# One activation per head, with bias and accumulated sum, in place of subtraction, exponential and sum

**Profiler page.** How to read it: one execution, slowest core, us unless ns; L and a number is a source line. 1 busy time by engine, 2 the same in 40 slices (tenths; PEclk the granted TensorE clock), 3 DMA queues, 4 the chain that set the end, 5 groups by cost and what they waited for, 6 DMA issues and landing times.

```text
span 489.4 us, 7341 instructions; the slowest of 8 cores (481.9 to 489.4 us)
## 1 busy us (share of the span) xinstructions
PE 431.3 (88%) x2574; PEld 328.1 (67%) x2574; DVE 373.2 (76%) x859; ACT 214.7 (44%) x384; POOL 204.1 (42%) x255
## 2 busy tenths in 40 slices
PE   4697989897599876979876989999999999999884
PEld 4476767575388654569655757887788877776653
DVE  5657788999776899676899977897876535568975
ACT  1554453543555332565443422423254475554340
POOL 8008665565430753540665600030000218778630
PEclk9988998999799999789998999999999999999998
DMA  5461100510000007400000001700000000000010
GB/s 151 119 142 46 64 1 1 105 37 1 1 1 1 0 1 207 116 1 1 0 2 0 0 1 41 198 1 1 2 0 1 0 1 0 3 1 0 2 53 33
DMA packets 26868, 16.39 MB, mean 33 GB/s; under 512 B 12984, under 2 KB 26064, under 8 KB 26832
## 3 DMA queue, kind: packets, MB, share of 16 engines
q1 hardware_dynamic: 26832, 15.93, 12.1%
HBM read 14.87 MB, written 1.06 MB: 33 GB/s over the span
## 4 chain that ended last, share of the span: by engine, by line
PE 46%; DVE 33%; SPq 5%; issue 5%; POOL 4%; ACT 4%; DMA 2%; DVEq 0%; POOLq 0%
PE pair_ps L638 6%; PE prT_ps L835 5%; PE proj_ps L638 5%; PE scores_ps L835 5%; PE y_ps L710 4%; PE pair_ps L692 4%; DVE den L1694 4%; DVE rs_a L1437 4%; PE pair_ps L864 3%; PE scores_ps L666 3%; PE y_ps L864 3%; DVE y_sb L1569 3%; DVE X L1597 3%; DVE rs_a L1436 3%; DVE sc L1674 2%
## 5 line engine op out<-in xcount | busy, mean ns | idle before, releaser
L1333 POOL TENSOR_TENSOR sc<-sc,mx 128x520 f32<-128x520 f32 x48 | 51.6, 1076 | 106.9 <-DVE mx L1684 106.9
L692 PE MATMUL pair_ps<-prT,vBD 128*128 128x512 f32 x96 | 55.5, 661 | 13.0 <-ACT oT L1054 7.5
L666 PEld LDWEIGHTS scores_ps<-kBD,qT 128*64 128x64 f32 x768 | 42.1, 139 | 29.2 <-issue 26.8
L710 PE MATMUL y_ps<-wo_late,oT 128*128 128x256 f32 x240 | 55.9, 385 | 0.3 <-ACT oT L1054 0.3
L666 PE MATMUL scores_ps<-kBD,qT 128*64 128x128 f32 x768 | 53.1, 283 | 0.0
L1342 POOL TENSOR_TENSOR pr<-sc,rc 128x512 f32<-128x512 f32 x48 | 51.5, 1074 | 0.0
L1067 ACT ACTIVATE sc<-sc 128x520 f32<-128x520 f32 x48 | 30.2, 635 | 47.6 <-POOL sc L1333 47.5
L710 PEld LDWEIGHTS y_ps<-wo_late,oT 128*128 128x128 f32 x240 | 45.1, 193 | 7.5 <-issue 1.2
L1694 DVE TENSOR_REDUCE den<-sc 128x8 f32<-128x520 f32 x48 | 32.9, 686 | 16.4 <-ACT sc L1067 15.8
L1328 POOL MEMSET sc<- 128x8 f32 (+1 forms) x50 | 5.6, 112 | 92.1 <-PE y_ps L864 60.5
L1323 POOL TENSOR_TENSOR bm<-bias_late,mk 128x512 f32<-128x512 f32 x32 | 43.0, 1346 | 0.0
(11 more groups left out here) (319 smaller groups left out, 1014.8 us busy)
## 6 DMA issues: line engine op xcount, KB each, us to landing
wq_landing<-in_L_cond_Wq SPq DMA_DIRECT2D x3, 1024.0 KB, 7.1
X<-in_x SPq DMA_DIRECT2D x4, 256.0 KB, 4.9
wo_early<-in_L_cond_Wo SPq DMA_DIRECT2D x1, 1024.0 KB, 8.8
wo_late<-in_L_cond_Wout SPq DMA_DIRECT2D x1, 1024.0 KB, 7.4
wo_early<-in_L_cond_w_down SPq DMA_DIRECT2D x1, 1024.0 KB, 7.3
wq_landing<-in_L_cond_w_gate SPq DMA_DIRECT2D x2, 512.0 KB, 9.6
qT<-in_L_cond_w_up SPq DMA_DIRECT2D x2, 512.0 KB, 8.2
wo_late<-in_L_cond_Wo SPq DMA_DIRECT2D x1, 1024.0 KB, 7.3
```

The source lines that it names most:

```text
L666: last = nc.tensor.matmul(scores_ps[b * S:(b + 1) * S, 2 * n:2 * n + 2, :].rearrange("p h j -> p (h j)"), qT[:, par, n, t * P + b * S:t * ...
L692: nc.tensor.matmul(pv_ps, vBD[:, u % 2, t, b].rearrange("p h d -> p (h d)"), prT[:, :, b * S:(b + 1) * S], start=True, stop=True).then_inc ...
L710: last = nc.tensor.matmul(y_bank(tile), oT[:, tile % 2, n, :], w["wo"][:, n, :], start=(n == 0), stop=(n == NP - 1))
L1333: nc.gpsimd.tensor_tensor(sc[:, heads, :], sc[:, heads, :], mx[:, heads].unsqueeze(2).to_broadcast([P, HALF, S + 1]), ALU.subtract).then_i ...
```

**Old kernel.**

| | us |
|---|---|
| median of three runs | 494.62 (490.25 to 499.34) |
| profiled execution, span of the slowest core | 489.4 |
| PE busy | 431.3 (88%) |
| DVE busy | 373.2 (76%) |
| ACT busy, 384 instructions | 214.7 (44%) |
| POOL busy | 204.1 (42%) |
| window 190 to 330 us (140 us, mostly cosine attention) | PE 122.84, DVE 116.35, ACT 59.36, POOL 51.11 |
| window 360 to 470 us (110 us, mostly the last attention) | PE 106.68, DVE 71.22, ACT 54.96, POOL 54.70 |

**Task.**

```python
sim = jnp.einsum('bhid,bjd->bhij', q, k)     # 16 heads, 64 queries, 1 + 64 keys
sim = sim + bias
sim = jnp.where(causal_mask, neg, sim)
sim = jnp.where(mask_p[:, None, None, :], sim, neg)
attn = jax.nn.softmax(sim, axis=-1)
out = jnp.einsum('bhij,bjd->bhid', attn, v)
```

**Modification.** POOL's subtraction of the maximum, with its semaphore `shifted`, is gone. VectorE's maximum is written negated. ScalarE waits for it and issues eight activations of 128 x 65, one a head, each with the head's column of `minus_max` as bias and with its sum accumulated into `den`. VectorE's sum is gone; its reciprocal waits for the last of the eight. POOL's mask of the next tile waits for `bm_ready`.

```diff
             def exponentials(tile, half):
                 heads = slice(half * HALF, (half + 1) * HALF)
-                sa.wait_ge(shifted, 2 * tile + half + 1)
-                nc.scalar.activation(sc[:, heads, :], sc[:, heads, :], ACT.Exp).then_inc(exp_done, 1)
+                sa.wait_ge(max_ready, 2 * tile + half + 1)
+                for h in range(heads.start, heads.stop):
+                    last = nc.scalar.activation(sc[:, h, :], sc[:, h, :], ACT.Exp, bias=minus_max[:, h:h + 1],
+                                                accum_out=den[:, h:h + 1])
+                last.then_inc(exp_done, 1)
...
                 if tile == 0:
                     pool.wait_ge(mask_landed, 16 * 2 * SEQ)
+                else:
+                    pool.wait_ge(bm_ready, 2 * tile)
...
-            def shift(tile, half):
-                heads = slice(half * HALF, (half + 1) * HALF)
-                pool.wait_ge(max_ready, 2 * tile + half + 1)
-                nc.gpsimd.tensor_tensor(sc[:, heads, :], sc[:, heads, :], mx[:, heads].unsqueeze(2).to_broadcast([P, HALF, S + 1]),
-                                        ALU.subtract).then_inc(shifted, 1)
...
                     more = t < TPG - 1 or after(u) is not None
-                    for half in range(2):
-                        shift(tile, half)
...
-                    nc.vector.tensor_reduce(mx[:, heads], sc[:, heads, :], AX_X, ALU.max).then_inc(max_ready, 1)
+                    nc.vector.tensor_reduce(minus_max[:, heads], sc[:, heads, :], AX_X, ALU.max, negate=True).then_inc(max_ready, 1)
...
-                def total():
+                def inverse():
                     ve.wait_ge(exp_done, 2 * tile + half + 1)
-                    own.add(nc.vector.tensor_reduce(den[:, heads], sc[:, heads, :], AX_X, ALU.add))
-
-                def inverse():
                     nc.vector.reciprocal(rc[:, heads], den[:, heads]).then_inc(rc_ready, 1)
 
-                return total, inverse
+                return (inverse,)
```

More of the change, by code:

```diff
@@ L205, in program @@
         mk = sb("mk", [P, S])
-        mx = sb("mx", [P, H])
+        minus_max = sb("minus_max", [P, H])
         den = sb("den", [P, H])
@@ L383, in program @@
         max_ready = sem("max_ready")
-        shifted = sem("shifted")
         exp_done = sem("exp_done")
```

**Outcome.** The kernel now needs 7.9% more time.

The changed kernel takes 531.72 us (median of four runs) against 496.98 us of the kernel before in the same sessions. The ratio of the undisturbed runs is 1.079, 95% interval 1.071 to 1.087: slower by about 38 us (531.7 against the 494.0 us of the kernel before in a later session). Each kernel had one run in a slower state (555.64 us, with one die at a lower clock, and 514.89 us), and it is left out of the ratio. The profiled execution spans 529.6 us.

The account below looks back on a forecast made before the run. It took three rings to share the tile: TensorE's matmuls, VectorE's maxima and sums, and the scores buffer. To 494.6 us it added 14 us for about 6 tiles and 14 for the other 18: about 523 us, range 498 to 560.

Parts of the forecast that it names:

- ScalarE's order of work: ScalarE, only 44% busy before, is not on the path by itself; the order of its instructions may put it there.
- two terms of 14 us each: Added time: 14 us for about 6 tiles with nothing else to do, another 14 us for the other 18.
- Price of a head: One head's exponential on ScalarE: some 0.25 us, estimated 0.36 with the accumulated sum, or 2.9 us a half.
- Ring in the last unit: ScalarE's copies and exponentials plus TensorE between copies: 10.8 us a tile against 8.45, +2.35 for about 6 tiles, 14 us.
- The other 18 tiles: Longer periods, VectorE and POOL relieved, but both halves' exponentials follow one another: +0.8 us each, another 14 us.
- Worth of the removals: Per tile, two POOL shifts of 1.08 us and two VectorE sums of 0.69 us removed: 2.1 and 1.4 us back.
- The way to the other side: Free accumulation, 0.25 us a head, last unit 9.0 us, 24 tiles at about minus 0.5: 483 us; faster by over 2%: 0.07.

**Why the prediction was right, and which of its terms were not.**

The prediction was slower, 523 us with a range of 498 to 560; the time was 531.7 us. The direction and the range held, and so did the kind of the mechanism: ScalarE's order of work, and not its busy share, puts the new work on the path. The sizes of the terms did not hold, and the largest single loss, at the copy that frees a projection bank, was not in the sum. That the total came near is luck: of two terms of 14 us each, one was far too large and the other far too small.

The main cause of the slowdown is the time for which the eight small activations and their eight accumulator reads hold ScalarE's in-order program: 2.66 us for a half (8 of a tile's 16 heads) against 0.52 us before, with TensorE waiting for the copies behind them. Shown directly: with one whole activation a half, and neither subtraction nor sum, the kernel takes 469.5 us; 2.0 us of useless work on ScalarE a half, put behind the signal for VectorE, so that nothing waits for its result, makes that 510.4 us. That is 41 of the 62 us that separate 469.5 from the changed kernel's 531.7. The remaining 21 us are not split up in full. In the cosine attention, where that useless work costs only 0.6 us, the changed kernel is longer by another 8.9 us on core 0, and these come from VectorE's reciprocal getting its signal 2 us later. Elsewhere the later signal and the changed kernel's further 0.15 us of ScalarE a half act together.

- Price of a head. The prediction derived 0.25 us for the activation of one head from rows of the trace before, and raised it to 0.36 for the accumulated sum, an estimate. Measured: 0.24 us for the activation, 0.09 us for a separate read of the accumulator, 0.33 in all, 2.66 us a half instead of 2.9. The part from rows was right to 0.01 us. Without the reads, and with constants for the sums, the changed kernel took 496.7 us, so the reads cost 35 us.
- Ring in the last unit. The prediction added up ScalarE's copies, both exponentials and the TensorE work between the copies to 10.8 us a tile against 8.45, for about 6 tiles, 14 us. Measured 10.05 us, and the chain is link by link the one that was added up. But the last unit's three periods, from its first tile to its last, grew only from 31.0 to 33.8 us together. Two of them had been 10.66 and 11.62 us before, with the chain going through VectorE's work at the unit's end. This term, number of tiles times growth, was too large.
- The other 18 tiles. Predicted +0.8 us each, 14 us. This step failed: it gave one average to stages with different limits. Measured on core 0: the eight tiles of the first attention +17.9 us, the four tiles of the third attention that carry projections +14.6 us, the cosine attention -3.4 us, together +29.1 us. Missing was the copy of the projection bank, which stands behind both halves' exponentials in ScalarE's program: at tile 16, the first of the third attention, TensorE idled 4.03 us for it and then ran at a granted clock of 0.50, and that one period grew from 9.98 to 16.41 us.
- Worth of the removals. The prediction noted 1.4 us of VectorE and 2.1 us of POOL a tile, but let them stand for an unstated part of the 0.8. Measured: 25 us over the kernel, from 494.0 to the 469.5 us of the kernel with one whole activation a half. The gain was real and was spent: in the cosine attention it was 12.9 us on core 0, of which the later signal took 8.9 back.
- The way to the other side, 483 us if a head cost 0.25 us, did not happen, and it was too hopeful: with 0.24 us a head and no sum at all the time was 496.7 us, because the units that carry projections already lose at that price: on core 0 tiles 0 to 4 took 3.6 us longer than in the kernel before and tiles 16 to 20 6.9 us, with a period of 14.34 us at tile 16 against 10.01.

**What to carry to other kernels.**

A helper engine that is under half busy can still own the path: look at what stands behind the new work in its program and who waits for that, above all copies that free a bank for TensorE. Splitting one wide activation into eight narrow ones for the sake of a per-partition bias and an accumulated sum multiplies the fixed cost; here 0.52 us a half became 2.66 us, which cost 62 us, to save 1.08 us on POOL and 0.69 us on VectorE, which was worth 25 us. Price both parts separately: the bias without the accumulated sum, with the sum back on VectorE, took 504.9 us, 27 us less than with both, and still 11 us more than the kernel before.

**What the hardware showed that was not expected.**

- An accumulated sum on ScalarE is a second instruction, ACTIVATION_READ_ACCUMULATOR, 190 ns long, which holds the engine 0.09 us beyond the activation: without the 384 of them the kernel took 35 us less.
- The step of an activation hardly depends on its width when it is narrow: 8 columns with bias and read took 0.28 us, 65 columns with both 0.33 us.
- TensorE's pause of 4 us at tile 16 was paid twice: the granted clock was 1.00 before it, 0.50 in the 3 us behind it and 0.65 in the next 3, and a pair of matmuls took 1.05 us instead of 0.62.
